# A two-layer vision tower on one core: second and third attention reordered, unread TensorE products moved

## The diff under test

In the second attention, group 1's projections and rotations now stand between the score, maximum and transposition steps of tiles 0 to 2, on PE, ACT and DVE. Tiles 3 to 5 follow, with attention and output projection one tile closer to their scores. In the third attention, tiles 0 to 2 are scored before group 1 is projected, and tiles 3 to 5 come after it. The three unread products ahead of each transposition of probabilities there are removed; 50 are issued before the first transposition of integers, ahead of its wait for the quantised rows, and 10 before the last one. On DVE the statistics of group 1's rows come behind the first queries and keys, and the quantisation of the first half's attention output comes ahead of the scaling of tiles 3 to 5. ACT's steps follow the same orders; its helper for the third attention's scales and values is split into `scales3` and `values3`, and the loop bodies of before become `raw2`, `values2` and `exps3`, unchanged.

```diff
-            for g in range(GROUPS):
+            def turn_rows2(g):
                 pe.wait_ge(S["x_normed"], 2 + g + 1)
                 rows_to_columns(xn, g, ("x1_t", g), "x_turned", ("x_t_ready", 4 + 2 * g + 2))
-                if g == 0:
-                    project_out1(1)
-                pe.wait_ge(S["x_t_ready"], 4 + 2 * g + 1)
-                for u in range(4):
-                    project_qk2(g, u)
-                    if u:
-                        swap_qk2(g, u - 1)
-                project_split(x_t, wv2_sb, g, ("v2", g), "v2_done", ("v2_copied", g + 1))
-                swap_qk2(g, 3)
+
+            turn_rows2(0)
+            project_out1(1)
+            pe.wait_ge(S["x_t_ready"], 4 + 1)
+            for u in range(4):
+                project_qk2(0, u)
+                if u:
+                    swap_qk2(0, u - 1)
+            project_split(x_t, wv2_sb, 0, ("v2", 0), "v2_done", ("v2_copied", 1))
+            swap_qk2(0, 3)
 
...
+            turn_rows2(1)
+            pe.wait_ge(S["x_t_ready"], 4 + 2 + 1)
+            project_qk2(1, 0)
+            pe.wait_ge(S["qk2_rotated"], 4)
+            masked_scores2(0)
+            project_qk2(1, 1)
+            swap_qk2(1, 0)
+            masked_scores2(1)
+            project_qk2(1, 2)
+            swap_qk2(1, 1)
+            turn_probs2(0)
+            project_qk2(1, 3)
+            swap_qk2(1, 2)
+            masked_scores2(2)
+            project_split(x_t, wv2_sb, 1, ("v2", 1), "v2_done", ("v2_copied", 2))
+            swap_qk2(1, 3)
+            pe.wait_ge(S["v2_copied"], 1)
+            attend2(0)
+            turn_probs2(1)
             pe.wait_ge(S["o2_t_blank"], 2)
-            for t in range(TILES):
-                pe.wait_ge(S["qk2_rotated"], 4 * (t // GROUP) + 4)
+            pe.wait_ge(S["qk2_rotated"], 8)
+            for t in range(GROUP, TILES):
                 masked_scores2(t)
-                if t >= 3:
-                    pe.wait_ge(S["v2_copied"], (t - 3) // GROUP + 1)
-                    attend2(t - 3)
-                if t >= 4:
-                    project_out2(t - 4)
-                if t >= 2:
-                    turn_probs2(t - 2)
-            attend2(TILES - 3)
-            project_out2(TILES - 4)
-            turn_probs2(TILES - 2)
-            turn_probs2(TILES - 1)
+                if t == GROUP + 1:
+                    pe.wait_ge(S["v2_copied"], 2)
+                attend2(t - 2)
+                project_out2(t - 3)
+                turn_probs2(t - 1)
             attend2(TILES - 2)
             project_out2(TILES - 3)
+            turn_probs2(TILES - 1)
+            project_out2(TILES - 2)
             attend2(TILES - 1)
-            project_out2(TILES - 2)
             project_out2(TILES - 1)
 
...
                 slot = take(pe, ("probs_t3", t), ("probs_t3", t + 1))
-                busy(slot[:, 1, :], 3)
                 pe.wait_ge(S["probs"], 2 * TILES + t + 1)
...
             def turn_ints(g, n):
 
+                slot = take(pe, ("ints_t", n), ("ints_t_ready", n + 1))
+                busy(slot[:, 1, :], (50, 0, 0, 10)[n])
                 pe.wait_ge(S["quantised"], n + 1)
-                slot = take(pe, ("ints_t", n), ("ints_t_ready", n + 1))
                 view = slot[:].bitcast(BF16)
                 for c in range(2):
                     for i, t in enumerate(group_tiles(g)):
...
-            project_ints(0)
-            for t in range(TILES):
-                if t == 1:
-                    project_ints(1)
-                pe.wait_ge(S["qk3_scaled"], 2 * (t // GROUP) + 2)
-                scores3(t)
-                if t >= 1:
-                    turn_probs3(t - 1)
-                if t >= 2:
-                    pe.wait_ge(S["v3_edges"], 2)
-                    pe.wait_ge(S["v3_scaled"], (t - 2) // GROUP + 1)
-                    attend3(t - 2)
-                if t >= 3:
-                    turn_back3(t - 3)
             def project_out3(g):
                 pe.wait_ge(S["ints_t_ready"], 2 + g + 1)
                 project_rows(q_int_t, tern[:, :, TERN_OUT:], g, ("attn3", g), "attn3_done", ("h3_ready", g + 1))
 
-            turn_probs3(TILES - 1)
-            turn_back3(TILES - 3)
-            pe.wait_ge(S["v3_scaled"], GROUPS)
-            attend3(TILES - 2)
-            attend3(TILES - 1)
-            turn_back3(TILES - 2)
-            turn_back3(TILES - 1)
+            project_ints(0)
+            pe.wait_ge(S["qk3_scaled"], 2)
+            scores3(0)
+            scores3(1)
+            scores3(2)
+            turn_probs3(0)
+            turn_probs3(1)
+            pe.wait_ge(S["v3_edges"], 1)
+            pe.wait_ge(S["v3_scaled"], 1)
+            attend3(0)
+            project_ints(1)
+            turn_probs3(2)
+            attend3(1)
+            turn_back3(0)
+            pe.wait_ge(S["qk3_scaled"], 4)
+            scores3(3)
+            attend3(2)
+            turn_back3(1)
+            scores3(4)
+            turn_probs3(3)
+            turn_back3(2)
+            scores3(5)
+            turn_probs3(4)
+            pe.wait_ge(S["v3_edges"], 2)
+            pe.wait_ge(S["v3_scaled"], 2)
+            attend3(3)
+            turn_probs3(5)
+            turn_back3(3)
+            attend3(4)
+            turn_back3(4)
+            attend3(5)
+            turn_back3(5)
             turn_ints(0, 2)
             project_out3(0)
             turn_ints(1, 3)
...
+            raw2(1, 0)
+            exps2(0)
+            raw2(1, 1)
+            exps2(1)
+            raw2(1, 2)
+            turned_probs2(0)
+            raw2(1, 3)
+            exps2(2)
+            values2(1)
+            columns2(0)
+            turned_probs2(1)
+            for t in range(GROUP, TILES):
                 exps2(t)
-                if t >= 3:
-                    columns2(t - 3)
-                if t >= 2:
-                    turned_probs2(t - 2)
-            columns2(TILES - 3)
-            turned_probs2(TILES - 2)
+                columns2(t - 2)
+                turned_probs2(t - 1)
+            columns2(TILES - 2)
             turned_probs2(TILES - 1)
-            columns2(TILES - 2)
             columns2(TILES - 1)
...
+            scales3(0)
+            values3(0)
+            exps3(0)
+            exps3(1)
+            turned_probs3(0)
+            exps3(2)
+            turned_probs3(1)
+            columns3(0)
+            scales3(1)
+            values3(1)
+            turned_probs3(2)
+            columns3(1)
+            exps3(3)
+            columns3(2)
+            exps3(4)
+            turned_probs3(3)
+            exps3(5)
+            turned_probs3(4)
+            columns3(3)
+            turned_probs3(5)
+            columns3(4)
+            columns3(5)
...
+            below_max2(0)
+            rotated(1, 0)
+            below_max2(1)
+            scaled_probs2(0)
+            rotated(1, 1)
+            rotated(1, 2)
+            below_max2(2)
+            scaled_probs2(1)
+            rotated(1, 3)
+            for t in range(GROUP, TILES):
                 below_max2(t)
-                if t >= 1:
-                    scaled_probs2(t - 1)
-                if t >= 4:
-                    out_rows2(t - 4)
+                scaled_probs2(t - 1)
+                out_rows2(t - 3)
             scaled_probs2(TILES - 1)
...
             h2_rows(0)
+            h2_statistics(0)
             quantised_rows(0)
             v.memset(o3[:, TILES - 1, :], 0.0)
             h2_rows(1)
             queries_and_keys3(0)
+            h2_statistics(1)
+            below_max3(0)
+            below_max3(1)
+            below_max3(2)
             quantised_rows(1)
-            below_max3(0)
             queries_and_keys3(1)
-            for t in range(1, TILES):
-                below_max3(t)
-                if t >= 3:
-                    scaled3(t - 3)
+            below_max3(3)
+            scaled3(0)
+            scaled3(1)
+            below_max3(4)
+            scaled3(2)
             dve.wait_ge(S["o3_scaled"], 3)
             statistics(RMS_PROJ, 0, o3[:, gt(0), :], square=True)
+            below_max3(5)
...
-            scaled3(TILES - 3)
             after(gained(0, RMS_PROJ, o3[:, gt(0), :], 1, centre=False))
-            scaled3(TILES - 2)
-            scaled3(TILES - 1)
             quantised_projection(0)
+            for t in range(GROUP, TILES):
+                scaled3(t)
             dve.wait_ge(S["o3_scaled"], TILES)
             statistics(RMS_PROJ, 1, o3[:, gt(1), :], square=True)
```

More of the change, by code:

```diff
@@ L1123, in _, with raw2, values2 @@
             act.wait_ge(S["norm_cols_loaded"], 16)
[L1124 to L1134, removed]
+            def raw2(g, u):
+                n = 4 * g + u
+                act.wait_ge(S["qk2_done"], n + 1)
+                if n >= 2:
+                    act.wait_ge(S["qk2_swapped"], n - 1)
+                    act.wait_ge(S["qk2_cos"], n - 1)
+                cols = live_cols(g)
```

(47 more changed lines are left out.)

## The computation

```python
h = tok(x)                          # patches, layernorm, product, layernorm, positions
h = h + decay_attn(layernorm(h))    # first attention, 12 heads of 16, gated
h = h + ffn0(layernorm(h))          # second attention, then 16 experts, top 2
h = h + bit_attn(layernorm(h))      # third attention
h = h + ffn1(layernorm(h))          # 8 experts and a shared one

# ffn0, attention: rmsnorm, 12 query heads of 64 on 3 key/value heads, rotary, causal
q, k, v = split(x @ w_qkv); q, k = rope(q), rope(k)
out = softmax(causal(q @ k.T / 8)) @ v;  out = out @ w_out

# third attention, 12 heads of 16: rows and weights rounded before each product
xq = round_int8(rmsnorm(x) * g);  wq = round_ternary(w)
q, k, v = split(xq @ wq.T)
o = softmax(q @ k.T / 4) @ v
out = round_int8(rmsnorm(o) * g2) @ round_ternary(w_proj).T
```

## The kernel as it stood

| What | Value |
|---|---|
| median of three | 415.89 us |
| the profiled execution | 416.28 us, span 414.4 us |
| PE busy | 324.1 us (78%) |
| DVE busy | 210.1 us (51%) |
| ACT busy | 103.0 us (25%) |
| POOL busy | 80.8 us (19%) |
| mean granted TensorE clock | 0.827 of full speed |
| chain that ended last | PE 65%, DVE 17%, DMA 6% |

### Profiler output for the unedited kernel

One profiled execution on the slowest core, in us unless ns is written; L12 is line 12 of the kernel. 1 busy time (PEld: TensorE's weight loads), 2 busy tenths in 40 slices (PEclk: granted clock), 3 DMA queues, 4 the chain that ended last, 5 costly groups with the idle time before them and its releaser, 6 DMA issues.

```text
span 414.4 us, 6913 instructions
## 1 busy us (share of the span) xinstructions
PE 324.1 (78%) x2703; PEld 254.3 (61%) x2703; DVE 210.1 (51%) x651; ACT 103.0 (25%) x234; POOL 80.8 (19%) x94
## 2 busy tenths in 40 slices
PE   5659997597899999614999999605599828598995
PEld 4654466463578888603999999504478625465663
DVE  1487336817866442387222222258742694347554
ACT  0044430021533223301333323004433313211110
POOL 3031500124430000005755532200000001000000
PEclk9986999588996699755899999955556956699999
DMA  7994000041000000911699991191000000000001
GB/s 238 264 332 103 0 2 2 2 134 37 2 0 2 2 2 29 329 52 40 181 312 325 313 296 38 40 299 59 0 2 2 4 1 2 0 2 1 0 2 44
DMA packets 21933, 36.15 MB, mean 87 GB/s; under 512 B 2683, under 2 KB 16683, under 8 KB 21771
## 3 DMA queue, kind: packets, MB, share of 16 engines
q1 hardware_dynamic: 19313, 30.78, 24.1%
q0 software_dynamic: 1824, 4.36, 3.1%
q10 hardware_dynamic: 762, 0.54, 0.5%
HBM read 32.67 MB, written 3.13 MB: 86 GB/s over the span
## 4 chain that ended last, share of the span: by engine, by line
PE 65%; DVE 17%; DMA 6%; SPq 4%; issue 4%; ACT 2%; POOL 1%; DVEq 0%; POOLq 0%
PE slot L727 6%; PE slot L743 5%; PE slot L650 5%; PE slot L732 4%; SPq L896 4%; DMA wg_sb<-wg 3%; PE slot L678 3%; PE slot L572 3%; PE slot L606 3%; PE slot L385 3%; PE slot L655 2%; PE slot L520 2%; PE slot L598 2%; PE slot L457 2%; PE slot L807 2%
## 5 line engine op out<-in xcount | busy, mean ns | idle before, releaser
L992 POOL TENSOR_TENSOR rstd<-var_eps,half_neg 111x3 f32<-111x3 f32 x20 | 17.3, 866 | 198.8 <-DVE var_eps L1339 95.0
L1692 DVE TENSOR_TENSOR area_c<-area_c,slot 128x384 f32<-128x384 f32 x19 | 10.5, 554 | 49.2 <-ACT area_c L1217 49.2
L650 PE MATMUL slot<-x_t,area_a 128*128 128x333 f32 (+1 forms) x72 | 23.6, 473 | 4.6 <-DVE area_c L1714 4.2
L1060 POOL DMA_INDIRECT area_c<-xs_dram,area_d x19 | 21.0, 1107 | 24.8 <-issue 24.8
L1070 POOL DMA_INDIRECT ys_dram<-area_c,area_d x19 | 18.7, 983 | 31.7 <-DVE area_c L1699 31.4
L774 PE MATMUL slot<-ident_bf,xn 111*96 111x111 bf16 x24 | 3.2, 305 | 24.4 <-DVE xn L1752 24.4
L678 PE MATMUL slot<-area_b,area_c 128*111 128x192 f32 (+1 forms) x108 | 20.9, 336 | 1.4 <-DVE h L1724 1.4
L650 PEld LDWEIGHTS slot<-x_t,area_a 128*128 128x128 f32 x72 | 14.4, 212 | 11.8 <-issue 7.7
L1714 DVE TENSOR_TENSOR area_c<-area_c,slot 128x333 f32<-128x333 f32 (+1 forms) x18 | 7.5, 459 | 23.8 <-ACT area_c L1237 23.8
L1205 ACT ACTIVATE area_c<-slot,norm_wide_sb 128x128 f32<-128x128 f32 x38 | 11.9, 364 | 30.4 <-PE slot L716 30.4
L678 PEld LDWEIGHTS slot<-area_b,area_c 128*111 128x111 f32 (+1 forms) x108 | 15.4, 165 | 6.6 <-issue 4.8
(11 more groups left out here) (278 smaller groups left out, 716.4 us busy)
## 6 DMA issues: line engine op xcount, KB each, us to landing
area_e<-w_gate_up SPq DMA_DIRECT2D x12, 576.0 KB, 6.7
area_a<-w_gate_up SPq DMA_DIRECT2D x7, 576.0 KB, 5.8
area_e<-w_down SPq DMA_DIRECT2D x12, 288.0 KB, 5.1
area_a<-patches SPq DMA_DIRECT2D x6, 336.0 KB, 12.1
area_a<-w_down SPq DMA_DIRECT2D x7, 288.0 KB, 3.9
area_b<-patch_cols SPq DMA_DIRECT2D x2, 999.0 KB, 11.9
area_a<-w SPq DMA_DIRECT2D x1, 1728.0 KB, 10.2
area_b<-w SPq DMA_DIRECT2D x1, 864.0 KB, 11.1
```

The costliest lines, as they stand in the source:

```text
L650: mm(slots[side][:, g, 0:live_cols(g)], w13_wide[:, e, side * FF1:(side + 1) * FF1], x_t[:, 0, gcols(g, live_cols(g))], start=True, stop=F ...
L992: nc.gpsimd.tensor_tensor(rstd[:, norm, gt(g)], ve[:, norm, gt(g)], half_neg[:, gt(g)], ALU.pow).then_inc(S["norm_rstd"], 1)
L1060: nc.gpsimd.indirect_dma_start(xb[:, n % XB, :], None, xs_dram, bass.IndirectOffsetOnAxis(ap=source_u[:, n:n + 1], axis=0)).then_inc(S[f"b ...
```

## A guess before measuring

The prediction took TensorE's own stream to set the order where the change acts. Its terms summed as 415.9 - 4 - 4 - 2 - 1 = 404.9, given as 405 us, range 398.5 to 411.5.

## Timing with the edit

Run time went down by 3.4%.

The kernel after takes 402.62 us, the median of four runs (399.70 to 403.60), beside 415.87 us before. The ratio is 0.9664, with a 95% interval of 0.9592 to 0.9737. The profiled execution took 399.70 us, the fastest of the four, so its span falls by 16.5 us where the medians fall by 13.3 us. Single runs scatter: the kernel before took 411.53 to 423.37 us in 32 later runs. Medians are of all runs of a kernel, and ratios leave out, on both sides, runs in a slower state, so a ratio is not the quotient of two medians.

The account below looks back on a forecast made before the run.

Parts of the forecast that it names:

- The second attention's clock: Second attention: wide projections between 37-column products keep the clock up; 5 us gained, less about 1 us of new waits.
- The removed threes: Third attention: six sets of three unread products, 6.8 us, go away; counted 4 us, as some stood in remaining waits.
- The halves: Third attention: DVE quantises the first three tiles' projection input while tiles 3 to 5 are still attended; 2 us.
- The 50 products: After the experts: unread products from 265.4 to near 279 us, inside the wait, cost nothing; only 1 us of gain.
- The idle time that was feared at their end: Before the quantised rows come, after the 50 unread products: 3 us of idling remain, so only 1 us gain.
- The ten later ones: Third attention: 10 later unread products, 3 to 5 us, fit in the wait for the second quantised half.

## Afterwards

### Why the prediction was right

The forecast was 405 us, by a sum of four gains. The measured 402.62 us came from the two reorderings, and not from all of the four terms as they were sized. In the traces the second attention fell by 5.5 us, because the same products ran at full clock throughout, and the third by 10.2 us, through shorter waits for DVE and less busy time of TensorE. With the second attention's old order put back alone the kernel took 408.05 us, 5.4 us more. With the third attention's old order put back alone, unread products as changed, it took 409.61 us, 7.0 us more. Together that is 12.4 of the 13.3 us. By the ratios the two are some 7.9 and 9.0 us, so each share is known to about 3 us only.

**The second attention's clock, counted as 4 us: right, and a little small.** The step was that three score tiles back to back drop the clock to half, and that wide projections between them keep it up, for 5 us less about 1 us of new waits. Before, TensorE was busy for 12.5 of 12.5 us at a granted clock of 0.50; after, the whole attention ran at 1.00, and the stretch fell from 60.5 to 55.0 us: TensorE was busy for 6.05 us less with the same products, and idled for 0.5 us more. The cause is the clock and not shorter waits: the kernel before with only nine unread wide products added between those scores kept 1.00 as well and fell from 60.5 to 56.1 us, although 2.0 us of work had been added.

The Trainium skill, page "TensorE: Matmul & The Clock Gate", section "Part 1: The HAM clock gate", says that a hardware monitor sets the clock by how busy TensorE has lately been: throttled by default, released by activity. The trace agrees on idling: after 17 us without work the first turn of integers took 0.80 us, and 0.49 us when unread products filled that time. It does not agree if busy is read as occupied time, since TensorE without an idle gap ran at 0.50.

**The removed threes, counted as 4 us: wrong, with the sign reversed.** The step priced 18 unread products at 1.46 and 0.82 us per three, and took most of it as a saving. What it missed is that these wide products hold the clock up. With them put back into the kernel after, the time was 397.60 us (396.93 to 398.60), below all runs without them. The stretch from 292 to 299 us ran at 0.95 instead of 0.50, and the third attention took 46.0 instead of 47.3 us, with the 18 products in it. With the old order and without the threes, the clock stayed at 0.50 for 34 us, and the third attention took 58.3 us, no less than the 57.5 us before. The threes are no sure means, though: before, three sets of them ran at half clock (1.46 us each) from 305 to 317 us, before the clock came back.

**The halves, counted as 2 us: right in kind, far too small.** The forecast began from TensorE's own stream as the limit where the change acts. In the third attention of the kernel before, TensorE was busy for only 42.4 of the 57.5 us, so waits could shrink as well. Divided at the first scores and at the end of the last turn back of rows, in us:

| Part of the third attention | before | after | old order put back | first half's quantisation put back | threes put back |
|---|---|---|---|---|---|
| first turn of integers to first scores | 10.3 | 7.0 | 10.0 | 6.9 | 6.9 |
| first scores to end of last turn back | 37.2 | 33.6 | 36.9 | 33.6 | 32.4 |
| its granted clock | 0.65 | 0.61 | 0.53 | 0.62 | 0.83 |
| from there to the last turn of integers | 10.0 | 6.7 | 11.4 | 9.3 | 6.7 |

Each part gives about a third of the 10.2 us. The first is a wait for DVE, whose statistics of group 1 now stand behind the first queries and keys; the forecast had named this step nowhere, and it was not put back alone. The 50 products have only 0.3 to 0.6 us of it: it was 10.0 us with them in the old order, and 7.5 us without them in the new one. The last part is the earlier quantisation of the first half, the one step that the forecast counted here; put back behind the last tiles, it lengthened this part by 2.6 us. The write that the forecast read for it, at 339.56 us, is the second half's; the first half's stood at 333.69 us. The middle part holds the 18 unread products too, before and with the threes put back. What the order of scores, projections and turns does there is seen without them: with the same products the new order took 33.6 us and the old one 36.9 us, TensorE being busy for 30.2 and 34.8 us at a mean clock of 0.61 and 0.53. Which step of that order carries it was not isolated.

**The 50 products, counted as 1 us: right, as far as the trace shows.** They start 3.9 us later than was assumed, run partly at half clock (12.65 us in all), and still end 0.7 us before the rows arrive. The first projection then runs at full clock. Without them the third attention took 1.1 us more, and the time was 404.64 instead of 402.62 us; the ratios differ by more, some 6 us. The idle time that was feared at their end is 0.7 us, not 3 us. The ten later ones took 3.5 us and ended 0.8 us before the last turn of integers, inside the wait, as was forecast; in the old order, at half clock, they took 4.5 us and held that turn up by about 1 us.

**What the sum left out:** the last stage took 76.5 us in the trace after, 2.2 us more than before. Its start, from 326 to 346 us, ran at a mean clock of 0.59, and in the traces of the other experiments this stage took 72.3 to 76.7 us. How soon the clock returns there varies from trace to trace and hides gains of 2 us. The kernel with the first half quantised late shows it: 2.6 us longer in the third attention, 2.5 us shorter in the last stage, and an equal time. Why the clock returned late in this trace was not settled.

In short: the mechanism of the second attention was right, but that the sum came out near was luck: an overrated term, the threes (4 us counted, a loss in fact), was offset by an underrated one, the third attention's order (2 us counted, 7.0 us measured by the medians).

### What to carry to other kernels

Before removing unread products to save TensorE time, look at the granted clock around them: if the stretch behind them is made of narrow products, they may be what keeps the clock up. Where narrow products must follow one another, put needed wide ones between them; it costs no extra work. And read a change's worth stretch by stretch between common instructions, since a clock that returns sooner or later in a following stage can hide 2 us.

### What the runs showed of the hardware

A busy TensorE does not keep its clock. In the second attention of the kernel before it was busy for 12.5 of 12.5 us at 0.50, mostly with scores of 37 columns and products of 111 columns, and with two sets of three unread wide ones among them. In the kernel with the third attention's old order and no threes it was busy for 32.02 of 34 us at 0.50, with integer projections of 259 and 192 columns in the first third of it. Nine products of 128 x 512 added between the scores of the first case (2.0 us) held 1.00 throughout. Which property of the products matters, their columns, their weight loads or their type, was not tested.

A loss of the clock can cost more than the filling that avoids it. With 18 unread products more, 6.2 us by their own rows (two sets of three at 1.46 and 1.49 us, four at 0.82 us), TensorE was busy for 29.1 instead of 30.2 us between the third attention's first scores and its last turn back, and the kernel was faster by 5.0 us in the medians.
